# A graph attention layer with feed-forward and experts: the stage behind the loop over blocks is moved into the loop

### What is the reference?

```python
xn = layernorm(x)
k_e, v_e = k[src] + We(edge), v[src] + We(edge)          # q, k, v: 256 x 256 products of xn, 8 heads
alpha = softmax over the edges of a node of (q[dst] . k_e) / sqrt(32)
out = segment_sum(v_e * alpha, dst)
x_r = xn @ Wskip.T + bskip
beta = sigmoid([out, x_r, out - x_r] @ Wbeta.T)
y = layernorm(xn + beta * x_r + (1 - beta) * out) * g1 + b1
y = layernorm(y + gelu(y @ W1.T + b1) @ W2.T + b2) * g2 + b2'   # 256 -> 1024 -> 256
x = x + y
m = layernorm(x)
shared = mlp(m)                                          # 256 -> 256 -> 128 -> 256
experts = 4 mlps(m)                                      # 256 -> 128 -> 64 -> 256 each
gates = softmax(m @ gW + gb); the two largest, softmax over them, weigh their experts
return x + shared + gated
```

### What does the change do?

The last stage no longer stands behind the loop; its steps are spread over the 8 groups of each block, one block of 128 rows at a time. In iteration b the queues do the attention of block b, division, skip, gate, layer norm and feed-forward of block b-1, the first layers of the experts of block b-2 and the last layers and the store of b-3. The unnormalized sums go through a new tensor in main memory, `u_rows`, block by block, so `U` holds one block. Products take 128 columns instead of up to 512. The small PSUM products of the last stage share `ring` with the transposes, and a bank `pX` takes the others. GpSimd computes the three powers of the layer norms between the gathers. The biases of the shared product and of the experts' last layer are added in one row. Behind the loop the same steps are run out for the last three blocks. Tile setup, weight loads (now ahead of the loop, on ScalarE's queue) and the run-out are left out below.

```diff
@@ ring order of a block @@
+                assert GB == 2 * SLOTS and len(PAIRS) == KB == 3 and KH == 8 and KD == 2
+
+
+
+                extra = {0: ["g3b", "r0"], 3: ["r2"], 4: ["g3a", "gl", "s1"], 5: ["e1"], 6: ["s2"], 7: ["e2"]}
+                late = {5: ["r1"]}
+                names = []
+                for j in range(GB):
+                    names += [("ea", j), ("ft1", j), ("ft2", j)] + extra.get(j, []) + [("ft0", j)] + late.get(j, [])
+                RB = len(names)
+                assert RB % 2 == 0
+                x_at = {name: k for k, name in enumerate(["o0", "project", "skip", "o1", "o2", "w1a", "w1b", "w2"])}
+                XB = len(x_at)
+                for k, name in enumerate(["o0", "o1", "o2"]):
+                    x_at[name, 2], x_at[name, 3] = XB + k, XB + 3 + k
+
...
@@ SyncE, in group j of a block @@
+                                    if j == 3:
+                                        sp.wait_ge(x_used, it + 1)
+                                        sp.wait_ge(merged, it + 1)
+                                        sp.sem_inc(load_turns, 1)
+                                        sp.dma_start(xb[:, :], a["x"][bass.ds(behind * P, P), :]).then_inc(x_tile_landed, 16)
+                                        sp.dma_start(u_d[bass.ds(behind * P + P, P), :], U[:, :, :].rearrange("p h c -> p (h c)")
+                                                     ).then_inc(u_stored, 16)
+                                    if j == 5:
+                                        sp.wait_ge(xn_used, it + 1)
+                                        sp.sem_inc(load_turns, 1)
+                                        sp.dma_start(xnb[:, :], xn_d[bass.ds(b * P, P), :]).then_inc(xn_landed, 16)
+                                    if j == 6:
+                                        sp.wait_ge(u_used, it + 1)
+                                        sp.wait_ge(u_stored, it * 16 + 32)
+                                        sp.sem_inc(load_turns, 1)
+                                        sp.dma_start(U[:, :, :].rearrange("p h c -> p (h c)"), u_d[bass.ds(again * (b * P + P), P), :]
+                                                     ).then_inc(u_landed, 16)
+                                    if j == 7:
+                                        sp.wait_ge(out_ready, it + 1)
+                                        sp.sem_inc(load_turns, 1)
+                                        sp.dma_start(out[bass.ds(((b + (NB - 4)) % (NB - 1)) * P, P), :], accb[:, :]).then_inc(out_stored, 16)
...
@@ GpSimd, in group j @@
+                                    gather(j + GA, range(3))
+                                    if j == 0:
+                                        root(it, 1, 1)
+                                    if j == 2:
+                                        root(it, 2, 2)
+                                    if j == 4:
+                                        root(it, 0, 3)
+                                    gather(j + GA, range(3, T))
...
@@ VectorE, new steps (cut) @@
+                        def moments(i, src):
+
+                            ch.step(dve.bn_stats(st3[:, :], src[:, :]))
+                            dve.sem_inc(dve_turns, 1)
+                            ch.step(dve.bn_aggr(mv[i][:, :], st3[:, :]))
+                            dve.tensor_scalar(var[i][:, :], mv[i][:, 1:2], LN_EPS, None, ALU.add).then_inc(var_ready, 1)
+
+                        def normalize(it, i, order, dst, src):
+
+                            dve.wait_ge(rstd_ready, it * 3 + order)
+                            return dve.tensor_scalar(dst[:, :], src[:, :], mv[i][:, 0:1], rstd[i][:, 0:1], ALU.subtract, ALU.mult)
...
+                        def add_ffn(it):
+
+                            from_x(it, "w2")
+                            ch.step(dve.tensor_add(fb[:, :], pX[:, 0:D], y2[:, :]))
+                            dve.sem_inc(x_emptied, 1)
+                            moments(1, fb)
+
+                        def add_x(it):
+
+                            ch.step(normalize(it, 1, 1, mb, fb))
+                            ch.step(dve.tensor_tensor(mb[:, :], mb[:, :], lnp[:, 2, :], ALU.mult))
+                            ch.step(dve.tensor_tensor(mb[:, :], mb[:, :], lnp[:, 3, :], ALU.add))
+                            dve.wait_ge(x_tile_landed, it * 16 + 16)
+                            ch.step(dve.tensor_add(tb[:, :], mb[:, :], xb[:, :]))
+                            dve.sem_inc(x_used, 1)
+
+                        def rows_of_m(it):
+
+                            normalize(it, 2, 2, mb, tb).then_inc(m_ready, 1)
...
+                        def weigh(e, half):
+
+                            ch.step(dve.scalar_tensor_tensor(out=accb[:, :], in0=pX[:, half * D:(half + 1) * D], scalar=we[:, e:e + 1],
+                                                             in1=accb[:, :], op0=ALU.mult, op1=ALU.add))
+
+                        def combine(it, ringed, part, tail=0):
+
+                            if part == 0:
+                                dve.wait_ge(out_stored, it * 16 + 16)
+                            from_x(ringed, f"o{part}", tail)
+                            if part == 0:
+                                ch.step(dve.tensor_add(accb[:, :], pX[:, 0:D], tb[:, :]))
+                            else:
+                                weigh(2 * part - 1, 0)
+                            if part < 2:
+                                weigh(2 * part, 1)
+                            dve.sem_inc(x_emptied, 1)
+                            if part == 2:
+                                dve.sem_inc(out_ready, 1)
 
                         for i in range(2):
...
@@ VectorE, in group j @@
-                                    if j == 1:
-                                        merge(bass.ds(pb, 1), it + 1)
                                     if j == 0:
                                         halves_out(1, it * GB + 1)
+                                        gates_last(it)
+                                    if j == 1:
+                                        add_x(it)
+                                        merge(it)
+                                    if j == 2:
+                                        divide_by_sum()
                                     if j == HB:
                                         halves_out(0, it * GB + (HB + 1))
                                     if j % HB == HB - 2:
                                         spread(j // HB, it * 16 + 32)
+                                    if j == 5:
+                                        gates_first(it, it)
                                     pt_out(it * GB + (j + 2))
+                                    if j == 0:
+                                        combine(it, it, 0)
+                                    if j == 1:
+                                        moments(2, tb)
+                                    if j == 2:
+                                        skip_less_out(it)
+                                        gate_sum()
+                                        rows_of_m(it)
+                                    if j == 3:
+                                        combine(it, it, 1)
+                                        after_attention(it)
+                                    if j == 4:
+                                        rows_of_y(it)
+                                    if j == 5:
+                                        combine(it, it, 2)
+                                        add_bias()
+                                    if j == 6:
+                                        gates_ranked(it)
+                                    if j == 7:
+                                        add_ffn(it)
                                 dve.wait_ge(corr_done, it + 1)
...
@@ ScalarE, in group j @@
                                     weights((j + 2) % GB, it * GB + (j + 3))
+                                    if j == 6:
+                                        exp_gates(it, 0)
                                     z_rows(j, it * GB + (GB + j + 1))
-                                    ea_out((j + 1) % GB, it * GB + (j + 2))
-                                    ft_out(j + 3, 1, RING0 + m, rb + (m + 1))
-                                    ft_out(j + 3, 2, RING0 + m + 1, rb + (m + 2))
+                                    k = ring_at["ea", j]
+                                    ea_out((j + 1) % GB, RING0 + k, rb + (k + 1))
+                                    k = ring_at["ft1", j]
+                                    ft_out(j + 3, 1, RING0 + k, rb + (k + 1))
+                                    if j == 6:
+                                        gelus(it, "w1a", 0)
+                                    if j == 3:
+                                        exp_z(it)
+                                    k = ring_at["ft2", j]
+                                    ft_out(j + 3, 2, RING0 + k, rb + (k + 1))
                                     if j == 0:
```

(144 more changed lines are left out.)

983 lines of the change are left out of this document (414 added, 569 removed).

### What did one profiled run look like?

How to read it: one execution, slowest core, us unless ns; L and a number is a source line. 1 busy time by engine, 2 the same in 40 slices (tenths; PEclk the granted TensorE clock), 3 DMA queues, 4 the chain that set the end, 5 groups by cost and what they waited for, 6 DMA issues and landing times. The chain is left out here.

```text
span 3547.1 us, 84663 instructions
## 1 busy us (share of the span) xinstructions
PE 3057.5 (86%) x28046; PEld 1983.9 (56%) x28046; DVE 1900.4 (54%) x4939; ACT 1414.2 (40%) x3447; POOL 1996.4 (56%) x2153
## 2 busy tenths in 40 slices
PE   7878888888888888888888888888885899999998
PEld 3445555555555555555555555555553556565565
DVE  6444444444444444444454445444445677777764
ACT  2234444444444444444444444444442332323322
POOL 3177777777777777777777777777772000000000
PEclk9989999999999999999999999999997999999998
DMA  6488888788888888888888888888886000000000
GB/s 215 177 242 243 243 242 242 240 243 240 245 243 243 244 242 243 243 244 244 244 243 243 243 244 245 244 244 242 243 232 183 12 29 24 27 21 24 22 18 18
DMA packets 343004, 670.47 MB, mean 189 GB/s; under 512 B 106692, under 2 KB 206894, under 8 KB 342944
## 3 DMA queue, kind: packets, MB, share of 16 engines
q0 software_dynamic: 159424, 522.25, 48.2%
q1 hardware_dynamic: 183520, 147.47, 14.5%
HBM read 637.23 MB, written 32.23 MB: 189 GB/s over the span
## 5 line engine op out<-in xcount | busy, mean ns | idle before, releaser
L710 POOL DMA_INDIRECT F<-kv_rows,srci x1990 | 1909.5, 960 | 644.7 <-issue 605.6
L945 PE MATMUL ring<-ident,F 128*128 128x128 f32 x3954 | 678.2, 287 | 371.1 <-DMA F<-kv_rows,srci 367.4
L869 ACT ACTIVATE FT<-ring 128x512 f32<-128x512 f32 (+1 forms) x1186 | 580.9, 524 | 672.7 <-PE ring L945 653.0
L945 PEld LDWEIGHTS ring<-ident,F 128*128 128x128 f32 x3954 | 443.1, 143 | 473.0 <-issue 404.0
L764 DVE TENSOR_REDUCE nmx<-pS 128x1 f32<-128x384 f32 x394 | 219.7, 558 | 659.4 <-PE pS L960 656.4
L976 PE MATMUL pZ<-F,PT 128*32 128x192 f32 x9408 | 492.9, 345 | 0.0
L875 ACT ACTIVATE Pw<-pS,nMn 128x384 f32<-128x384 f32 x394 | 228.7, 580 | 627.5 <-DVE nMn L765 517.9
L1281 POOL TENSOR_TENSOR rs<-vr,half 128x4 f32<-128x4 f32 (+2 forms) x39 | 37.9, 972 | 757.3 <-DVEq L1317 757.3
L976 PEld LDWEIGHTS pZ<-F,PT 128*32 128x32 f32 x9408 | 322.2, 117 | 200.0 <-issue 35.9
L770 DVE COPY PT<-pPT 128x384 f32<-128x384 f32 x393 | 219.2, 558 | 285.2 <-PE pPT L966 274.7
L955 PE MATMUL pS<-FT,qh 128*32 128x320 f32 x3152 | 317.5, 477 | 8.6 <-issue 7.5
(11 more groups left out here) (201 smaller groups left out, 3648.4 us busy)
## 6 DMA issues: line engine op xcount, KB each, us to landing
F<-in_edge_attrT SPq DMA_DIRECT2D x792, 80.0 KB
F<-kv_rows,srci POOLq DMA_INDIRECT x1990
F<-in_dst SPq DMA_DIRECT2D x792, 20.0 KB
raw<-in_src SPq DMA_DIRECT2D x808, 1.2 KB
kv_rows<-kvs SPq DMA_DIRECT2D x6, 1792.0 KB, 6.5
qb<-q_cols SPq DMA_DIRECT2D x100, 64.0 KB
U<-in_x SPq DMA_DIRECT2D x7, 896.0 KB, 11.4
xn_rows<-xs SPq DMA_DIRECT2D x7, 896.0 KB, 6.9
```

What stands on the lines that cost most here:

```text
L710: pool.indirect_dma_start(out=F[s][:, t, DE:FP], out_offset=None, in_=kv_d, in_offset=bass.IndirectOffsetOnAxis(ap=idx, axis=0),).then_inc ...
L869: act.activation(FT[j % 2][:, :, t0 * P:t1 * P], ring[n % 2][:, 0:KD * w].rearrange("p (k e) -> p k e", e=w), ACT.Copy).then_inc(ring_empt ...
L945: m = pe.transpose(ring[n % 2][:, k * w + (t - t0) * P:k * w + (t - t0 + 1) * P], F[j][:, t, KAT + k * QW:KAT + k * QW + P], ident[:, :])
```

### How long did it take before?

| | before |
|---|---|
| time, median of 3 (lowest to highest) | 3547.46 us (3543.48 to 3554.81) |
| profiled execution, its own time | 3548.89 us |
| its span | 3547.1 us |
| mean granted TensorE clock | 0.954 |
| PE busy | 3057.5 us (86%) |
| PEld busy | 1983.9 us (56%) |
| DVE busy | 1900.4 us (54%) |
| ACT busy | 1414.2 us (40%) |
| POOL busy | 1996.4 us (56%) |
| bytes moved by DMA | 670.47 MB |

### What was expected?

The prediction took TensorE to replace GpSimd as the loop's limit: about 145 us ahead of the loop, 49 x 63 = 3090 us in it and about 60 us of draining gave 3290 us, 8 in 10 between 3150 and 3450.

### What happened to the run time?

The edit saved 1.2% of the run time.

| | before | after |
|---|---|---|
| time, median (lowest to highest) | 3547.74 us (3543.48 to 3554.81) | 3504.19 us (3501.06 to 3506.93) |
| ratio to before, 95% interval | | 0.9875 [0.9857, 0.9893] |
| profiled span | 3547.1 us | 3505.2 us |
| mean granted TensorE clock | 0.954 | 0.954 |
| PE / DVE / ACT / POOL busy | 86 / 54 / 40 / 56% | 89 / 59 / 46 / 59% |

The kernel became 1.25% faster, 44 us. The forecast of 3290 us was a gain of 257 us.

The account below looks back on a forecast made before the run.

Parts of the forecast that it names:

- the 145 us put ahead of the loop: Before the loop: about 145 us forecast for everything ahead of it, the weights' load included.
- the loop at 63 us a block: Changed loop: 58 us of TensorE's work plus 5 us of waits a block, 49 x 63 = 3090 us.
- The pace passes from GpSimd to TensorE: Changed loop: GpSimd needs 54.5 us a block, TensorE 58 us, so TensorE becomes the limit.
- No loss by 128 columns instead of 512: Moved products: 128 columns at a time instead of 512 were expected to cost no loss.
- 58 us of TensorE's work: Changed loop: 43 us of TensorE's existing work plus 15 us from the moved stage, per block.
- 5 us of waits a block: Changed loop: 5 us a block added for uneven work and for PSUM banks handed back and forth in order.
- The run-out: Behind the loop: about 60 us for draining three stages with one block each.
- 780 us: Last stage behind the loop in the kernel before: about 780 us, nearly all of which the change removes.
- The rival: Loop: VectorE's dependent chains and GpSimd's powers behind gathers lock engines together; 70 us a block, 3640 us; slower given 0.08.

### Why was the prediction wrong: right direction, a sixth of the size?

The time was forecast at 3290 us, from 3547; it came out at 3504, a gain of 44 us where 257 were forecast. Two steps of the forecast failed, and each makes up about half of the miss of 214 us. The first is the 145 us put ahead of the loop: it took 255 us to the first merge. The second is the loop at 63 us a block, 58 of TensorE's work and 5 of waits: it took 65.15 us, 59.4 and 5.8. That is 105 us in the loop and 108 us outside it (313 us where 205 were forecast).

**What made the outcome.** The stage behind the loop, 854 us behind the last merge, shrank to a run-out of 58 us. But every one of the 49 blocks grew from 50.5 to 65.15 us, 718 us in all, and the loop began 36 us later. Only TensorE's slack beside the gathers could be filled, 50.5 less 43 us a block; the rest of the moved products lengthens the loop, as the forecast had it. But of the 14.65 us by which a block grew, at least 5 were avoidable. VectorE reaches the maximum of the scores late because the moved steps stand ahead of it. ScalarE has the exponential of the scores at the head of its queue and waits with it. Behind the exponential stand the copies that empty the PSUM banks of TensorE's transposes, and TensorE waits up to 2.4 us. This convoy of three engines is the main cause. With the exponential moved behind the first of the transposes' copies, and nothing else but the gates' small exponential with it, the kernel took 3259.4 us, 245 less. That is the difference between the gain of 44 us that was measured and one of 288.

**The pace passes from GpSimd to TensorE: right.** TensorE was forecast at 43 + 15 = 58 us a block. With the exponential moved it was busy 56.65 us, at a granted clock of 1.00; the 43 us had been read in a loop with 0.95. With the second feed-forward product cut to an eighth, 3.2 us a block of TensorE, that version gained 3.0 us a block.

**No loss by 128 columns instead of 512: right.** A 128-column instruction of the first feed-forward product costs 32.0 / 256 = 0.125 us in the changed loop, a quarter of 512 columns 0.113 us. Over the 34 products of that width a block, two instructions each, this is 0.8 us.

**58 us of TensorE's work: 1.4 us a block too low; its clock was not considered.** After the change TensorE was busy 59.4 us a block, and its clock fell to half behind the longest waits (0.91 and 0.66 in the two stretches of 4 us shown, 0.97 in the mean). With VectorE's steps of two groups moved behind the next maximum, the idle time was 5.6 us where it had been 5.8, the clock rose to 1.00, the busy time fell to 57.7 us and the kernel gained 89 us. So some 1.7 us a block was clock. The rest of the way to 56.65 us, 1.0 us, is not explained. The Trainium skill, "TensorE: Matmul & The Clock Gate", section "HAM oscillation — how this bites in real kernels", describes a loop in which waits for DMA slow the array again in every round. The trace shows the same pattern with waits for ScalarE instead: in three blocks in a row the clock fell to between 0.66 and 0.70 in a stretch of 4 us behind the same waits.

**5 us of waits a block: nearly right in size, by luck.** It was 5.8. The forecast took them as hand-overs of banks between uneven steps; 31.6 of 44 idle us in 500 were the convoy, and without it 3.4 us a block were left. That such waits also have a price in clock was left out.

**145 us ahead of the loop: wrong, by 110 us.** This was read off the slices, as the end of the first stage. In the trace of the kernel before, the first merge starts at 219.4 us: the gathers start at 177 us, and the first groups must be filled. That is 74 us of the error. The other 36 us came with the change. Most of them are the loads of the moved stage's weights on ScalarE's queue, of which one of single elements held it for 13.4 us: issued from SyncE in the first stage instead, they gave back 25 us, and 28 at the first merge. The last 8 us stay open. The forecast named the weights' load but gave it nothing beyond its 145. The run-out, forecast at 60 us, took 58 behind the last merge. The same sum for the kernel before would have shown the gap: 145 + 49 x 50.5 + 780 us are 3400 us, where 3547 were measured. Of the 148 us that are missing, 74 lie ahead of the first merge and 74 behind the last one.

**The rival was half right.** It said that VectorE's chains and GpSimd's powers would lock the engines together, at 70 us a block. VectorE's part was real: TensorE's waits for ScalarE's copy of the edge attributes fell from 31.6 to 12.2 us in 500 when only VectorE's steps were moved. GpSimd waited 89.9 us in 500 for the variances of the layer norms, but no wait for a gather stands among TensorE's in that stretch. The link that carried VectorE's delay to TensorE, ScalarE's queue, was not in it. Two other suspects fell: without Gelu, and so without its table loads, the kernel took 3503.3 us, the same; and in the kernel before, the exponential moved in the same way gave 3544.9 us against 3545.6.

Still open is how much of the remaining idle time could go. With the exponential behind the second of the transposes' copies and the loads early, 2.7 us a block are left and the kernel takes 3205 us.

### What carries over to other kernels?

When work moves into a loop that one engine paces, first ask which queue order was harmless only because of the slack that the work will fill. An instruction that waits for a slow partner must not stand ahead of copies that empty another engine's banks; one such line was worth 245 us of 3504 here. Take the length of a start or an end from an instruction that both kernels have at the same place, not from the slices. Add up the terms for the kernel before too, and see whether they give its measured time. And where TensorE's waits stand close together, price them twice, once as idle time and once for the clock behind them.

### What did the runs show of the hardware?

- A few waits of TensorE in a row, the longest of 2.41 us, were followed by a granted clock of 0.91 and 0.66 in the next two stretches of 4 us, and the products that stand there took 436 ns in the mean over 8 blocks, against 288 ns without these waits. The sum of the idle time does not decide it: 44 us idle in 500 went with a clock of 0.97 in one loop and 1.00 in another. The longest wait was 2.4 us in the first and 1.4 us in the second; in the kernel before it was 2.5 us, with a clock of 0.95.
- Taking work off TensorE lowered its clock: with the second feed-forward product cut in the changed kernel, from 0.97 to 0.95, and of 3.2 us a block only 2.3 were gained, with the idle time unchanged at 5.8 us.
- A load of 128 x 8 single floats held the queue that issued it for 13.4 us; the loads of the two large feed-forward weights took 0.5 us each.
- Two activation table loads of 1283 ns in every block cost no time here: 3503.3 us without them, 3504.2 with them.
